# Layer one of a two-layer graph network: a fourth edge tile fetched by TensorE per three turns, and ScalarE's row shares regrouped

## The chip, the cores and the metric

The kernel runs on one core of a Trainium2 chip. The metric is device time in microseconds, from the start of the program to its end. The time before is the median of three runs; one further execution was recorded by the hardware profiler, and all views below are of that one.

## The reference, cut to what matters

A graph of 3125 nodes (160 channels each: 64 scalars and 32 vectors of three components) and 103125 edges sorted by their destination. Two layers, one after the other:

```
h = relu(layernorm(x));  x = x + layer0(h, edges);  h = relu(layernorm(x));  x = x + layer1(h, edges)
layer0: per edge  hid = silu(edge_scalars @ fc_w1 / 8);  w = hid @ fc_w2 / 8      # 224 weights of its own
        message = products of w, the source node's row h[src] and edge_attr (1 + 3 numbers)
        agg = segment_sum(message, dst);  out = agg @ lin2 (+ self term, gates)
layer1: the same shape without weights of an edge's own: out = relu(segment_sum(f(h[src], edge_attr), dst) @ W)
```

What matters here is that for each edge the 640-byte row of its source node has to be brought from the table of rows to the place where the products read it.

## The kernel before, in words

Edges are taken in tiles of 128 (one a partition), 7 tiles to a group, 4 groups (u = 0 to 3) to a turn. There are 116 groups, which are 29 turns. After two leading turns the turns go in periods of three (p = 0, 1, 2); eight of the nine periods are one loop on the hardware (`stages`), the ninth is written out, as the leading turns are. GpSimd's program is written out whole. In what follows "layer one" is the first layer, index 0 in the code (`own_weights`).

Each engine has its own program and they meet at semaphores. For a group, in layer one:

- **GpSimd** gathers the source rows, one indirect DMA a tile (`gather`, L704). It may begin a tile's slot in `g` when the products of the same group a turn earlier are done, so it can be up to a turn ahead.
- **TensorE** in stage o: `edge_weights(o)` (L956, 14 matmuls in two halves; it waits for ScalarE's `silu` of the group and, half by half, for the products of the group before), `hidden(o+1)` (L942), `aggregate(o-1)` (L988, 56 matmuls), and in stage 1 of a turn also `lin2` (L1013). All of it is in the order of the program.
- **ScalarE** in stage o: `silu(o+1)` (L728), in stage 1 also `copy` of what lin2 made (L734), and then its share of the rows that are fetched one by one.
- **VectorE** in stage o: `select(o)` (L802, L806), `products(o)` (L852, L858, L866; 3.9 us), `turn(o-1)` (L877; the one of group 0 waits for lin2), and in stages 2 and 3 two additions each to the accumulator (L891).

Not every tile is gathered by GpSimd. In layer one, of the 84 tiles of a period:

- Three (tile 6 of group 2 of each turn) are **fetched by TensorE**. VectorE compares the 128 wanted node numbers with all 3200 (`compare`: a cast, L819, and the comparison, L824, at the end of stage 3, for the next turn). TensorE multiplies the 25 matrices that come out by the node rows in SBUF (`find`, L1003, 25 fp32 matmuls that the profile counts as 50, at the head of stage 1) into a half bank of `sums` (`found_at`) that group 0's aggregate also uses. ScalarE copies the result to its slot in `g` (`put`, L745, at the head of stage 1). The aggregate of group 0 waits for that copy (`found_copied`).
- Two (tile 6 of group 3 at p = 0 and p = 1) are **fetched row by row**: 128 small DMAs each, with node numbers read into registers 12 at a time (`fetch_rows`, L609 the load, L612 the DMAs). SyncE fetches the first, ScalarE the second, spread over the twelve stages of a period by `SHARES`. ScalarE issues a stage's share at the end of the stage.

So GpSimd gathers 79 tiles a period in layer one. Which tile is fetched where is set by `PICKED`, `MORE_AT` and `PICK_ROWS`. Layer two has the same parts with other counts, and neither its tables nor its shares are touched.

Of the kernel before, what the change touches and what calls it, by code (L numbers as in the profile page):

```python
# [29 lines left out]
ACT = mybir.ActivationFunctionType  # L30
# [53 lines left out]


PICKED = ((2,), (0, 2))
MORE_AT = ((), (0,1,2))
PICK_ROWS = ((2,), (0, 1, 2))

PERIOD = 3  # L90
LEAD = ITERS % PERIOD
# [1 line left out]
assert LEAD == PERIOD - 1  # L93
ROW_TILES = (2, 2)
PARTS = (48, 48, 32)
SHARES = ((12,) * 8 + (12, 12, 8, 0),) * 2
AT_ONCE = 12
assert all(sum(n) == P for n in (PARTS, *SHARES))
LOAD_CHECK = "a transfer with a computed address is checked against the table's end"
# [2 lines left out]
def build(nc, x, node_vec, src_idx, src_rows0, src_rows1, src_by_row, node_id, dst_idx, edge_sh, edge_feat, ident, iota, lin_sc, lin_sc_scale,  # L102
# [7 lines left out]
    with ctx:  # L110
# [381 lines left out]
        def edge_layer(layer):  # L492
# [44 lines left out]
            def pick_after(o, s, p, ahead):  # L537
# [4 lines left out]
                    return then.index(u), nxt  # L542
                return None

            def fetched(p, s, u):

                return u in picks_of(p) and not (own_weights and s is not None and s >= GROUPS - UNROLL)
# [175 lines left out]
            def scalar(act):  # L723
                def silu(f, o, s):
                    act.wait_ge(hid_done, UNROLL * f + (o + 1))
                    if s is None or s >= 2:
                        act.wait_ge(w_done, 2 * UNROLL * f + (2 * o - 2))
                    nc.scalar.activation(hid[:, o % 2, :], hid_ps[:], ACT.Silu,  # L728
                                         scale=float(S_CH) ** -0.5).then_inc(silu_done, 1)

                def copy(f, end):

                    act.wait_ge(lin2_done, f + end)
                    nc.scalar.activation(lin_out, lin_ps, ACT.Copy).then_inc(lin2_copied, 1)  # L734

                def put(f, p, e, u, i, nxt, first):

                    act.wait_ge(found, pick_number(f, p, e, i, nxt) + 1)
                    if not first:
                        free = UNROLL * nxt + u + 1 - UNROLL  # L740
                        if own_weights:
                            act.wait_ge(prod_done, 2 * UNROLL * f + 2 * free)
                        else:
                            act.wait_ge(agg_done, UNROLL * f + free)
                    nc.scalar.activation(g[:, slot(-1, u, TILES - 1), :], found_at[:, i, 0:D], ACT.Copy).then_inc(found_copied, 1)  # L745

                def row_part(f, it, o, s, p, e, k):

                    if ROW_TILES[layer] < 2 or o >= UNROLL or p < -1 or (p == PERIOD - 1 and s is not None):
                        return  # L750
                    part = (p + 1) % PERIOD
                    tile = e if part else e + 1
                    n = part * UNROLL + o
                    shares = SHARES[layer]
                    a, b = sum(shares[:n]), sum(shares[:n + 1])
                    if b > a == 0:
                        begin_rows(act, 1, f, tile, p >= 0)
                    fetch_rows(act, mybir.EngineType.Activation, 1, a, b)
                    if b > a and b == P:
                        load_by_row(act, 1, k + 1)  # L760

                def stage(f, it, o, s, p, e, k):
                    if own_weights:
                        if s == GROUPS - 1:
                            nc.scalar.activation(acc[1][:, 1, :], zero[0:ROWS[1], :].to_broadcast([ROWS[1], ACC_W]),
                                                 ACT.Copy).then_inc(acc1_clear, 1)
                        if o == 1:
                            if fetched(p, s, 2):
                                put(f, p, e, 2, 0, 0, s == 1)
                            else:  # L770
                                act.sem_inc(found_copied, 1)
                    else:
                        if s == 0:
                            put(f, p, e, 0, 0, 0, True)
                        if pick_after(o, s, p, 1):
                            put(f, p, e, (o + 1) % UNROLL, *pick_after(o, s, p, 1), s is not None and s + 1 < UNROLL)
                    if own_weights:
                        if s == 0:
                            silu(f, 0, 0)
                        if s is None or s + 1 < GROUPS:  # L780
                            silu(f, o + 1, None if s is None else s + 1)
                    if o % UNROLL == own_weights and (s is None or s >= UNROLL):
                        copy(f, 1 if o >= UNROLL else 0)
                    row_part(f, it, o, s, p, e, k)

                if ROW_TILES[layer] == 2:
                    load_by_row(act, 1, 0)
                with passes(act) as r:
                    stages(act, r, stage, GROUPS + 2)
                    if ROW_TILES[layer] == 2:  # L790
                        rows_end(act, 1, r)

            def vector(dve):
# [17 lines left out]
                def compare(f, p, e, u, i, nxt, fresh):  # L811


                    m = pick_number(f, p, e, i, nxt)
                    if i == 0:
                        dve.wait_ge(named_in[layer], 16 * f + (16 * nxt + 16))
                    if i or not fresh:
                        dve.wait_ge(match_done, m)
                    nc.vector.tensor_copy(wanted, named[:, pick_rows.index(u), :]).then_inc(named_read, 1)  # L819
                    dve.wait_ge(named_read, m + 1)  # L820
                    if not fresh:
                        dve.wait_ge(found, m if own_weights else m - 1)
                    wide = [P, NT, P]
                    nc.vector.tensor_tensor(match[layer][i], wanted.unsqueeze(1).to_broadcast(wide),  # L824
                                            node_id_sb[:].unsqueeze(2).to_broadcast(wide),
                                            ALU.is_equal).then_inc(match_done, 1)

# [65 lines left out]
                def stage(f, it, o, s, p, e, k):  # L893
# [3 lines left out]
                    if s is None or s < GROUPS:  # L897
                        select(f, it, o, s)
                        if pick_after(o, s, p, 2):
                            compare(f, p, e, (o + 2) % UNROLL, *pick_after(o, s, p, 2), s is not None and s + 2 < UNROLL)  # L900
                        if s == GROUPS - 2:
                            accumulate(f, it, range(UNROLL), 0)
                        if own_weights:
                            products(f, it, o, 0, s, p, e)
                            if tiles_of(s) == TILES:
                                products(f, it, o, 1, s, p, e)
                            if o == UNROLL - 1 and s != GROUPS - 1:
                                if s == GROUPS - 1 - UNROLL:
                                    dve.wait_ge(named_in[layer], 16 * f + 32)
                                    dve.sem_inc(named_read, 1)  # L910
                                    dve.sem_inc(match_done, 1)
                                else:
                                    compare(f, p, e, 2, 0, 1, False)
                    if s is None or 1 <= s <= GROUPS:
                        turn(f, o - 1, None if s is None else s - 1)
                    if s == GROUPS:
# [16 lines left out]
            def tensor(pe):  # L933
# [27 lines left out]
                def aggregate(f, it, o, s, p, e):  # L961
# [2 lines left out]
                    if s is None or s >= 2:  # L964
                        pe.wait_ge(turn_done, UNROLL * f + (o - 1))
                    if own_weights and o == 0 and fetched(p, s, 2):
                        pe.wait_ge(found_copied, f + 1)
                    if o % UNROLL == 1 and (s is None or s >= UNROLL):

                        pe.wait_ge(lin2_copied, f)  # L970
# [25 lines left out]
                def find(f, p, e, i, nxt, first=False):  # L996


                    if own_weights and not first:
                        pe.wait_ge(turn_done, UNROLL * f - 1)  # L1000
                    pe.wait_ge(match_done, pick_number(f, p, e, i, nxt) + 1)
                    for t in range(NT):
                        last = nc.tensor.matmul(found_at[:, i, 0:D], match[layer][i][:, t, :], H[:, t, :],  # L1003
                                                start=(t == 0), stop=(t == NT - 1))
                    last.then_inc(found, 1)

# [11 lines left out]
                def stage(f, it, o, s, p, e, k):  # L1018
                    before = None if s is None else s - 1
                    if not own_weights:  # L1020
                        if s == 0:
                            find(f, p, e, 0, 0)
                        if pick_after(o, s, p, 1):
                            find(f, p, e, *pick_after(o, s, p, 1))
                    elif o == 1:
                        if fetched(p, s, 2):
                            find(f, p, e, 0, 0, s == 1)
                        else:
                            pe.sem_inc(found, 1)
                    if own_weights:  # L1030
                        if s == 0:
                            hidden(f, 0, 0)
# [366 lines left out]
```

## Time and profile before

| what | value |
|---|---|
| median of 3 runs | 1930.11 us (1929.91 to 1932.04) |
| the profiled execution: its own time, its span | 1931.31 us, 1929.5 us |
| layer one, by the trace | from about 45 to 1001 us |
| TensorE matmuls, weight loads (share of the span) | 92%, 81% |
| VectorE, ScalarE, GpSimd | 71%, 9%, 73% |
| granted TensorE clock, mean | 0.965 |
| chain of waits: largest shares | GpSimd 43%, TensorE 25%, issue 17%, ScalarE's queue 6% |

A share is an average over the head, two layers and the part between them. The chain of waits is followed back from the last instruction; a long stretch of one engine in it says that this engine set the time there. Spans of GpSimd are rough. "Issue" before an instruction is time in which its engine waited for nothing that the profile shows.

### The profile page before, as it was taken

The numbers are of one execution on the slowest core, as the hardware profiler recorded it, in microseconds if no ns is written. First come the engines' busy times: TensorE is split into PE (matmuls) and PEld (weight loads), VectorE is DVE, ScalarE is ACT, GpSimd is POOL, SyncE is SP. The second block draws the span as 40 slices with busy tenths as digits, with TensorE's granted clock in tenths as the row PEclk, the third lists the DMA queues.
The fourth block names the chain that finished last, engine by engine and source line by source line (L and its number), as shares of the span: only waits on it lengthen the run. The fifth ranks groups of instructions, "written<-read, shape, count | busy, mean of one in ns | idle before, by whom it ended". The sixth has DMA issues, their size and how long they took to land.

```text
span 1929.5 us, 58852 instructions
## 1 busy us (share of the span) xinstructions
PE 1774.4 (92%) x16896; PEld 1557.2 (81%) x16896; DVE 1371.1 (71%) x2793; ACT 175.4 (9%) x402; POOL 1403.6 (73%) x1496
## 2 busy tenths in 40 slices
PE   6999898988988889889885999999999999999998
PEld 4767676766767667677655999999999999999998
DVE  6888787878787887788878566656566665666654
ACT  5100000001010001010122000000000000000000
POOL 2777777777777777777755777777777777777774
PEclk9999999999999999999977999999999999999999
DMA  6333333334333443334323333232232323323233
GB/s 240 103 104 105 105 105 104 106 94 116 94 106 104 103 107 103 106 94 115 102 62 91 76 74 76 73 76 77 72 77 72 77 72 77 74 75 76 74 75 92
DMA packets 112842, 180.07 MB, mean 93 GB/s; under 512 B 31064, under 2 KB 80496, under 8 KB 112352
## 3 DMA queue, kind: packets, MB, share of 16 engines
q0 software_dynamic: 70224, 119.94, 25.2%
q1 hardware_dynamic: 35288, 53.34, 8.8%
q10 hardware_dynamic: 6968, 2.93, 0.7%
q8 instruction: 108, 1.77, 0.4%
q14 instruction: 254, 2.08, 0.3%
HBM read 169.95 MB, written 6.14 MB: 91 GB/s over the span
## 4 chain that ended last, share of the span: by engine, by line
POOL 43%; PE 25%; issue 17%; ACTq 6%; DVE 4%; DMA 2%; ACT 1%; DVEq 0%; POOLq 0%
POOL g L704 43%; PE sums L1003 8%; PE sums L988 6%; ACTq L612 5%; PE w_ps L956 5%; PE hid_ps L942 3%; PE sums L1013 2%; DMA g<-node_table 1%; DMA g<-node_table,src 1%; DVE work L858 1%; ACTq L609 1%; ACT work L728 1%; PE w_ps L481 1%; DVE work L852 1%; ACT lin_sb L734 0%
## 5 line engine op out<-in xcount | busy, mean ns | idle before, releaser
L704 POOL DMA_INDIRECT g<-node_table,src x1463 | 1389.0, 949 | 476.5 <-issue 460.8
L1003 PE MATMUL w_ps<-H,work 128*128 128x160 f32 x2900 | 403.5, 299 | 1.5 <-issue 1.5
L1003 PEld LDWEIGHTS w_ps<-H,work 128*128 128x128 f32 x2900 | 397.1, 190 | 1.7 <-issue 1.7
L858 DVE TENSOR_TENSOR work<-w_ps,g 128x384 f32<-128x384 f32 (+3 forms) x693 | 297.6, 457 | 69.7 <-PE w_ps L956 38.3
L956 PE MATMUL w_ps<-fc_sb,work 64*128 64x224 f32 x1612 | 226.2, 387 | 97.1 <-ACT work L728 57.2
L877 DVE STREAM_TRANSPOSE turned<-sums 128x160 f32<-128x160 f32 x232 | 79.4, 342 | 322.9 <-PE sums L1013 225.1
L988 PEld LDWEIGHTS sums<-work,sel 128*32 128x32 f32 x6448 | 200.4, 112 | 110.7 <-issue 70.4
L956 PEld LDWEIGHTS w_ps<-fc_sb,work 64*128 64x128 f32 x1612 | 174.6, 196 | 130.7 <-issue 63.9
L806 DVE TENSOR_TENSOR sel<-mixed,sh 128x896 f32<-128x896 f32 x232 | 251.4, 1084 | 26.6
L988 PE MATMUL sums<-work,sel 128*32 128x160 f32 x6448 | 249.9, 306 | 0.0
L992 PE MATMUL sums<-g,sel 128*128 128x160 f32 x1612 | 237.3, 301 | 9.7 <-DMA g<-node_table,src 9.6
L992 PEld LDWEIGHTS sums<-g,sel 128*128 128x128 f32 x1612 | 224.7, 190 | 12.8 <-DMA g<-node_table,src 12.3
L824 DVE TENSOR_TENSOR work<-mixed,node_id_sb 128x3200 f32<-128x3200 f32 x58 | 202.5, 3491 | 4.5
L1003 PE MATMUL sums<-H,acc 128*128 128x160 f32 x1400 | 197.5, 301 | 0.0
L1003 PEld LDWEIGHTS sums<-H,acc 128*128 128x128 f32 x1400 | 191.1, 190 | 7.9 <-issue 7.9
L824 DVE TENSOR_TENSOR acc<-mixed,node_id_sb 128x3200 f32<-128x3200 f32 x55 | 192.0, 3492 | 4.1
L1003 PE MATMUL w_ps<-H,acc 128*128 128x160 f32 x1350 | 187.8, 299 | 0.0
L1003 PEld LDWEIGHTS w_ps<-H,acc 128*128 128x128 f32 x1350 | 184.2, 190 | 0.0
L852 DVE TENSOR_TENSOR work<-w_ps,g 128x256 f32<-128x256 f32 x462 | 155.7, 377 | 0.0
L942 PE MATMUL hid_ps<-feat,fc_sb 128*128 128x512 f32 x232 | 147.5, 721 | 1.5 <-issue 1.5
L1013 PE MATMUL sums<-turned,big_sb 128*80 128x128 f32 (+1 forms) x1044 | 128.0, 278 | 0.9 <-DVE turned L877 0.9
L1013 PEld LDWEIGHTS sums<-turned,big_sb 128*80 128x80 f32 (+1 forms) x1044 | 118.9, 158 | 8.8 <-issue 7.0
(85 smaller groups left out, 647.4 us busy)
## 6 DMA issues: line engine op xcount, KB each, us to landing
g<-node_table SPq DMA_DIRECT2D x2304, 0.6 KB
g<-node_table ACTq DMA_DIRECT2D x2304, 0.6 KB
feat<-edge_feat_dram SPq DMA_DIRECT2D x60, 512.0 KB
g<-node_table,src POOLq DMA_INDIRECT x1463
named<-src_rows_dram SPq DMA_DIRECT2D x30, 192.0 KB
X<-x_dram SPq DMA_DIRECT2D x5, 400.0 KB, 6.4
node_table<-H SPq DMA_DIRECT2D x5, 400.0 KB, 2.7
named<-src_rows_dram SPq DMA_DIRECT2D x30, 64.0 KB
```

What stands on the lines that cost most here:

```text
L612: eng.dma_start(g[k:k + 1, to, :], table[layer][bass.ds(node, 1), :]).then_inc(row_landed[i], 16)
L704: nc.gpsimd.indirect_dma_start(out=g[:, slot(p, u, j), :], out_offset=None, in_=table[layer], in_offset=bass.IndirectOffsetOnAxis(ap=src[: ...
L806: nc.vector.tensor_tensor(sel[:, o % 2, 0:n, :].rearrange("p t (k n) -> p t k n", k=4), hot[:, 0:n, :].unsqueeze(2).to_broadcast([P, n, 4, ...
L824: nc.vector.tensor_tensor(match[layer][i], wanted.unsqueeze(1).to_broadcast(wide), node_id_sb[:].unsqueeze(2).to_broadcast(wide), ALU.is_e ...
L852: return nc.vector.tensor_tensor(blocks(at), w[:, :, h * S_CH:(h + 1) * S_CH].rearrange("p t (m c) -> p t m c", m=2), rows[:, :, 0:S_CH].r ...
L858: nc.vector.tensor_tensor(blocks(at), w[:, :, 2 * S_CH + j * V_CH:2 * S_CH + (j + 1) * V_CH].unsqueeze(2).to_broadcast([P, n, m, V_CH]), r ...
L942: nc.tensor.matmul(hid_ps[:], fc1_sb[:], feat[:, half, within * HID:(within + 1) * HID], start=True, stop=True).then_inc(hid_done, 1)
L956: last = nc.tensor.matmul(w_ps[:, h, part[2 * h + j] - a, 0:W_N], hid[at, o % 2, (2 * h + j) * P:(2 * h + j + 1) * P], fc2_sb[at, :], tile ...
L988: last = nc.tensor.matmul(sums[at, o % 2, 0:width].rearrange("p (m n) -> p m n", n=WIN), sel[:, o % 2, j, at], row, tile_position=(0, k * ...
L992: last = nc.tensor.matmul(sums[:, o % 2, 0:D], sel[:, o % 2, j, :], g[:, slot(p, o % UNROLL, j), :], **first_last)
L1003: last = nc.tensor.matmul(found_at[:, i, 0:D], match[layer][i][:, t, :], H[:, t, :], start=(t == 0), stop=(t == NT - 1))
L1013: last = nc.tensor.matmul(lin_ps[:, r, :].rearrange("p (u n) -> p u n", n=WIN), big[:, m, r * rows_of:(r + 1) * rows_of], turned_all[:, :, ...
```

## The change

- `MORE_AT` and `PICK_ROWS` of layer one: in turns with p = 1, tile 6 of group 0 is also fetched by TensorE. GpSimd gathers 78 tiles a period. The named rows that are loaded each turn are now two tiles' (128 KB after 64 KB).
- For it, VectorE makes a second comparison in the turn before (p = 0), in stage 2 behind `products(2)`; the one for group 2 stays in stage 3. TensorE's second find stands at the head of stage 3 of that turn, and ScalarE's second `put` in the same stage. The aggregate of group 2 waits for that copy. Both finds use the same comparison buffer and the same half bank.
- ScalarE's shares in layer one are 8, 20, 8, 8 in the four stages of turns with p = 2 and p = 0, and 10, 20, 10, 0 with p = 1 (before: 12 each, and 12, 12, 8, 0). In stage 1, and in stage 3 of p = 0, the share is issued at the head of the stage, ahead of `put` and of `silu`.

```diff
-MORE_AT = ((), (0,1,2))
-PICK_ROWS = ((2,), (0, 1, 2))
+MORE_AT = ((1,), (0, 1, 2))
+PICK_ROWS = ((0, 2), (0, 1, 2))
-SHARES = ((12,) * 8 + (12, 12, 8, 0),) * 2
+SHARES = ((8, 20, 8, 8) * 2 + (10, 20, 10, 0), (12,) * 8 + (12, 12, 8, 0))
...
+            def more_next(p):
+                return own_weights and p >= -1 and (p + 1) % PERIOD in more_at
...
                 def stage(f, it, o, s, p, e, k):          # ScalarE
+                    finds = own_weights and (o == 1 or (o == UNROLL - 1 and more_next(p)))
+                    if finds:
+                        row_part(f, it, o, s, p, e, k)
...
                             if fetched(p, s, 2):
-                                put(f, p, e, 2, 0, 0, s == 1)
+                                put(f, p, e, 2, picks_of(p).index(2), 0, s == 1)
...
+                        if o == UNROLL - 1 and more_next(p):
+                            put(f, p, e, 0, 0, 1, False)
...
-                    row_part(f, it, o, s, p, e, k)
+                    if not finds:
+                        row_part(f, it, o, s, p, e, k)
...
                             products(f, it, o, 0, s, p, e)            # VectorE
                             if tiles_of(s) == TILES:
                                 products(f, it, o, 1, s, p, e)
+                            if o == UNROLL - 2 and more_next(p):
+                                compare(f, p, e, 0, 0, 1, False)
...
-                        pe.wait_ge(found_copied, f + 1)            # TensorE, aggregate
+                        pe.wait_ge(found_copied, pick_number(f, p, e, picks_of(p).index(2)) + 1)
+                    if own_weights and o == UNROLL - 2 and more_next(p):
+                        pe.wait_ge(found_copied, pick_number(f, p, e, 0, 1) + 1)
...
                     if own_weights and not first:             # TensorE, find
-                        pe.wait_ge(turn_done, UNROLL * f - 1)
+                        pe.wait_ge(turn_done, UNROLL * f + (1 if nxt else -1))
...
                         if fetched(p, s, 2):                        # TensorE, stage
-                            find(f, p, e, 0, 0, s == 1)
+                            find(f, p, e, picks_of(p).index(2), 0, s == 1)
                         else:
                             pe.sem_inc(found, 1)
+                    elif o == UNROLL - 1 and more_next(p):
+                        find(f, p, e, 0, 1)
```

## Rows read from the trace of the kernel before

**Rows 1.** Groups of instructions, 100 to 950 us: count, busy us, mean ns, idle before.
```profile
L704 POOL DMA_INDIRECT g<-node_table,src x679 | 643.6, 948 | 207.2 <-issue 202.9 <-DVE work L852 4.3
L1003 PE MATMUL sums<-H,acc 128*128 128x160 f32 x1300 | 183.5, 301 | 0.0
```

**Rows 2.** Chain that ended last, 200 to 1003 us: start, length, what.
```profile
204.29 2.67 DMA g<-node_table,src
...
436.32 0.61 ACT work L728
...
979.78 2.51 DMA g<-node_table,src
```

**Rows 3.** Busy us by stretch: span, PE, PEld, DVE, ACT, POOL, then clock, DMA.
```profile
400.00:450.00 50.00, 42.79 (x510) 32.39 (x511) 40.47 (x98) 4.87 (x9) 37.79 (x41) 0.93 0.39 102
```

**Rows 4.** Timeline of TensorE, a turn of p = 0: start, length, what, idle before.
```profile
411.50 1.77 PE L956 MATMUL w_ps<-fc_sb,work 64*128 64x224 f32 x14 [3.24 <-issue]
...
416.30 7.06 PE L1003 MATMUL sums<-H,acc 128*128 128x160 f32 x50
423.28 1.78 PE L956 MATMUL w_ps<-fc_sb,work 64*128 64x224 f32 x14
...
426.05 2.11 PE L988 MATMUL sums<-work,sel 128*32 128x160 f32 x56
428.09 1.99 PE L1013 MATMUL sums<-turned,big_sb 128*96 128x128 f32 x16
430.00 1.78 PE L956 MATMUL w_ps<-fc_sb,work 64*128 64x224 f32 x14
...
437.04 2.93 PE L956 MATMUL w_ps<-fc_sb,work 64*128 64x224 f32 x14 [2.17 <-ACT work L728]
...
448.29 7.06 PE L1003 MATMUL sums<-H,acc 128*128 128x160 f32 x50
```

**Rows 5.** Timeline of VectorE, the same turn, and the next period's loop end.
```profile
430.18 0.35 DVE L877 STREAM_TRANSPOSE turned<-sums 128x160 f32<-128x160 f32 x1 [1.93 <-PE sums L1013]
...
438.68 0.88 DVE L858 TENSOR_TENSOR work<-w_ps,g 128x384 f32<-128x384 f32 x2
...
441.96 0.61 DVE L852 TENSOR_TENSOR work<-w_ps,g 128x192 f32<-128x192 f32 x2
...
442.80 3.49 DVE L824 TENSOR_TENSOR acc<-mixed,node_id_sb 128x3200 f32<-128x3200 f32 x1
...
514.56 0.40 DVE L802 TENSOR_TENSOR mixed<-mixed,rel 128x224 f32<-128x224 f32 x1 [3.31 <-issue]
```

**Rows 6.** Timeline of ScalarE and its queue in layer one.
```profile
423.47 0.30 ACT L745 ACTIVATE g<-sums 128x160 f32<-128x160 f32 x1 [6.78 <-PE sums L1003]
...
448.25 0.60 ACT L728 ACTIVATE work<-hid_ps 128x512 f32<-128x512 f32 x1 [5.40 <-issue]
449.38 4.93 ACTq L612 DMA_DIRECT2D g<-node_table  x12
...
468.93 3.12 ACTq L612 DMA_DIRECT2D g<-node_table  x8
```

**Rows 7.** Timeline of ScalarE's queue in layer two: two shares in one piece.
```profile
1209.79 10.74 ACTq L612 DMA_DIRECT2D g<-node_table  x24
...
1240.91 9.01 ACTq L612 DMA_DIRECT2D g<-node_table  x20
```

**Rows 8.** Timeline of TensorE: four of layer one's 28 finds.
```profile
114.01 7.06 PE L1003 MATMUL sums<-H,acc 128*128 128x160 f32 x50
...
217.67 7.06 PE L1003 MATMUL sums<-H,acc 128*128 128x160 f32 x50
...
909.70 7.06 PE L1003 MATMUL sums<-H,acc 128*128 128x160 f32 x50
...
941.17 7.06 PE L1003 MATMUL sums<-H,acc 128*128 128x160 f32 x50
```

**Rows 9.** Timeline of VectorE: layer one's last additions.
```profile
999.63 1.29 DVE L891 TENSOR_TENSOR acc<-acc,lin_sb 96x64 f32 x4 [2.17 <-ACT lin_sb L734]
```

More of the change, by code:

```diff
@@ L744, in put @@
                             act.wait_ge(agg_done, UNROLL * f + free)
-                    nc.scalar.activation(g[:, slot(-1, u, TILES - 1), :], found_at[:, i, 0:D], ACT.Copy).then_inc(found_copied, 1)
+                    nc.scalar.activation(g[:, slot(-1, u, TILES - 1), :], found_at[:, 0 if own_weights else i, 0:D],
+                                         ACT.Copy).then_inc(found_copied, 1)
                 def row_part(f, it, o, s, p, e, k):
@@ L823, in compare @@
                     wide = [P, NT, P]
-                    nc.vector.tensor_tensor(match[layer][i], wanted.unsqueeze(1).to_broadcast(wide),
+                    nc.vector.tensor_tensor(match[layer][0 if own_weights else i], wanted.unsqueeze(1).to_broadcast(wide),
                                             node_id_sb[:].unsqueeze(2).to_broadcast(wide),
@@ L912, in stage @@
                                 else:
-                                    compare(f, p, e, 2, 0, 1, False)
+                                    compare(f, p, e, 2, 1 if more_next(p) else 0, 1, False)
                     if s is None or 1 <= s <= GROUPS:
@@ L999, in find @@
                     if own_weights and not first:
-                        pe.wait_ge(turn_done, UNROLL * f - 1)
+                        pe.wait_ge(turn_done, UNROLL * f + (1 if nxt else -1))
                     pe.wait_ge(match_done, pick_number(f, p, e, i, nxt) + 1)
                     for t in range(NT):
-                        last = nc.tensor.matmul(found_at[:, i, 0:D], match[layer][i][:, t, :], H[:, t, :],
+                        last = nc.tensor.matmul(found_at[:, 0 if own_weights else i, 0:D], match[layer][0 if own_weights else i][:, t, :], H[:, t, :],
                                                 start=(t == 0), stop=(t == NT - 1))
```

## The prediction

> **What bounds the kernel now.** Begin with the chain of waits, cut to layer one, because the shares of the page average over two layers. Up to 204 us it still holds gathers that GpSimd issued; then none until the very end, at 979.78 [rows 2]. In between it goes from TensorE over ScalarE's row issue to `silu` and back to TensorE, with one pause of some 3 us a period, the end of the hardware loop ("issue", 3.24 us on TensorE, 3.31 on VectorE, once a period: [rows 4, 5]). So from 204 us on GpSimd doesn't set the time of layer one: the ring of TensorE, VectorE and ScalarE does.
>
> The groups of instructions show how close GpSimd is all the same: 679 gathers in 850 us are one each 1.252 us [rows 1], 79 a period are 98.9 us. The ring needs, by the finds [rows 8], (909.70 - 217.67) / 7 = 98.9 us a period, one of the seven without the loop's end. The two are balanced. Whatever makes GpSimd faster gains nothing unless the ring gets faster too, and what is added to the ring is paid.
>
> In the stretches TensorE's matmuls are busy 42.8 of 50 us, VectorE 40.5, GpSimd 37.8 at its full pace [rows 3]. None is full, so the order within a turn has to be read, from the timelines. I call F the start of the find in stage 1 and T the start of `turn(0)`, which waits for lin2. In the turn shown F = 416.30 and T = 430.18: **F to T is 13.88**. TensorE is solid in it: find 6.98, weights 1.71, hidden 1.06 (aggregate starts at F + 9.75), aggregate 2.04, lin2 1.91 [rows 4]. **T to the next F is 18.11** (448.29). The next two turns repeat this, the third with the loop's end in it; the three are 98.8 together.
>
> **The change part by part.**
>
> 1. GpSimd: one gather less a period, 1.25 us, nine times 11.3 us. It is off the ring, so 0 of it reaches the end. If the ring kept pace it would all be gained: that is the optimistic bound.
>
> 2. ScalarE's rows ahead of `put`, in all 27 turns that issue rows in stage 1. Now `put` starts when the find ends (423.47, F + 7.17: [rows 6]), long before aggregate(0) needs it at F + 9.75. After the change 8 rows (stage 0) and 20 rows (stage 1) stand between `silu(1)` and `put`. `silu(1)` can't start before hidden(1) is done, which is when aggregate(-1) starts, F - 2.0; say F - 1.9. From the start of a silu to the first row behind it 1.13 us (448.25 to 449.38), 8 rows 3.12 [rows 6], then 20 rows. Layer two's trace has such a piece: 20 rows in 9.01, 24 in 10.74, with the load of the second dozen numbers inside [rows 7]. Between 8 and 20 there is one more load: 10.74 less two dozens of 4.6 to 4.9 leaves 0.9 to 1.5, I take 1.3. Sum: -1.9 + 1.13 + 3.12 + 1.3 + 9.01 = F + 12.7, then 0.2 and the copy's 0.30: aggregate(0) starts at F + 13.3 instead of F + 9.75. **F to T becomes 17.4**, and 18.2 where p = 1 (30 rows, 0.78 more). Bounds: 16.9 (gap 0.9, silu at once) to 18.5. What could hide it is work on TensorE between hidden(2) and aggregate(0): there is none, and VectorE has finished `products(1)` and idles as well (it waits 1.93 now: [rows 5]).
>
> 3. The same regrouping pays back behind T. Now 12 rows follow the copy of lin2, `silu(3)` comes late and TensorE waits until 437.04 [rows 2, 4]; the dozen in stage 2 makes `silu(4)` late as well. With 8 rows in these stages both follow their hidden at once. Then VectorE limits: products(3) end at T + 12.4 (442.57: [rows 5]); the second half of the next weights starts there, 1.0, then hidden 1.06 and aggregate 2.04. **T to F becomes 16.6**, and with the loop's end 17.6 (TensorE's pause of 3.24 lies mostly beside VectorE's work). So a turn's regrouping costs 3.5 and gives back 1.5.
>
> 4. The fourth tile, in p = 0, nine times. VectorE's products(2) end at T + 5.7 (3.9 us from T + 1.8, as the products of rows 5). The second comparison follows, 442.80 + 3.49 less 442.57, so 3.7 us: done T + 9.4. TensorE has finished aggregate(1) at T + 4.6 and waits 4.8 us with everything else of its program queued behind the find: the weights of group 3, hidden and aggregate(2). Find T + 9.5 to 16.5, weights (3) to 18.2, hidden 19.25, aggregate(2) 21.3 (the copy is done at T + 17, ScalarE being free by then), weights of the next group 23.0, hidden 24.1, aggregate(3) 26.1. VectorE starts products(3) at T + 17.6 and ends them at T + 21.5, in time. **T to F in p = 0 becomes 26.1**, which is 9.5 more than part 3 gives. Bounds: 7.0, the find alone, if the comparison's wait were hidden; 11.8, wait and find, if nothing of the VectorE-limited 2.2 were absorbed. The find's half bank is free (`turn(0)` long done). The second named tile (64 KB more a turn) is loaded almost a turn ahead: 0.
>
> 5. TensorE's clock. The row behind the 2.17 us wait shows weights of 2.93 us against 1.78, and 6.44 us until the next weights' likely start against 4.81 (428.09 - 423.28): half rate, 1.2 instead of 2.4 GHz, in a stretch that was granted 0.93 on average [rows 3, 4]. Behind the 3.24 us pause it is at full rate. After the change there are four waits of 3.3 to 4.8 us a period. I take one slow stretch of 1.6 us more, bounds 0 and 6.4 (four).
>
> The Trainium skill's "TensorE: Matmul & The Clock Gate" (section on HAM oscillation) says that a kernel whose TensorE pauses again and again for other engines keeps falling back to half rate, each pause anew. The trace agrees in one place and not in the other; by that rule the sum would be at the 6.4 bound, some 43 us above mine.
>
> **The sum.** A period after: p = 0: 17.4 + 26.1 = 43.5 (before 32.0); p = 1: 18.2 + 16.6 = 34.8; p = 2: 17.4 + 17.6 = 35.0. Together 113.3 against 98.8.
> - Leading turn: +2.
> - First period (114.01 to 217.67 before, 103.7, still limited by gathers): 113.3, +9.6.
> - 217.67 to 909.70 before, 692.0: 6 x 113.3 + 112.3 (no loop's end) = 792.1, +100.1.
> - The last period's p = 0 (909.70 to 941.17, 31.5): 43.5, +12.0.
> - The tail to 999.63 [rows 9]: put's delay +4.3, less the silu and gather waits that go (2.5 us of gather at 979.78), +1.
> That is +124.7, and 9 x 1.6 = 14.4 for the clock: +139. Layer two is as before. On the profiled execution's own 1931.3 us that gives 2070.4; the median is 1.2 us lower, so 2069, rounded **2070 us**.
>
> **The rivals.**
>
> A. GpSimd is the bound and the ring has room. For it: GpSimd issues without pause, TensorE's weight loads fill only 32.4 of 50 us [rows 3]. Against it: no gather in the chain between 204 and 980. By this 11.3 us less: 1919. The Trainium skill, "Perfetto Trace Analysis", Identifying the Most-Contended Engine, judges TensorE's headroom by the share of weight loads, not of matmuls; 32.4 of 50 reads as room for a find of 7 us, and the result would be this rival's. I give it little, as order and not capacity sets this ring.
>
> B. Slower, but by the fourth tile alone: rows ahead of `put` cost nothing because ScalarE starts them earlier or issues them faster than layer two's rows say. It decides if 28 rows take under 11 us. Then the turns gain up to 1.5 and the tile costs 7 to 9.5: between 9 x 9.5 - 27 x 1.5 = +45 and 9 x 9.5 = +86, 1976 to 2017.
>
> C. More than forecast: each long wait is followed by half rate, and the slow weights delay VectorE too: 125 + 58 = +183, 2114.
>
> D. The change doesn't do what it says: the extra find stands in a turn in which it saves nothing, or both effects fall beside each other. Time within 0.2% of before.
>
> **How the numbers follow.** Forecast 0.70 (own range 2045 to 2100), B 0.14, C 0.08, A 0.06, D 0.02. The range reaches from inside B to C: 2000 to 2115. Faster by over 0.2% 0.05 (A), within 0.2% 0.03, slower 0.92; 0.2% is about what a measurement of this kernel can tell from no change.
>
> **What would show it.** In the profile after: finds of 7 us, 37 instead of 28, and in p = 0 a second one 27 us after the first with a TensorE idle of 4.8 us ahead of it, released by VectorE's comparison; `put` at F + 12.9, not F + 7.2, and aggregate(0) released by ScalarE with over 3 us idle; no wait of the weights for `silu` in stage 3; GpSimd with real waits for products; layer one's period 113 to 119 us; layer two unchanged at some 928 us. Wrong if aggregate(0) follows hidden(2) without a gap, if the second find starts right behind aggregate(1), or if the chain in layer one is GpSimd's.

## The result, and the profile after

The changed kernel takes 2169.7 us in the median of ten runs (2148.8 to 2190.8) against 1931.1 (1929.7 to 1935.5): a ratio of 1.121, 95% interval 1.118 to 1.124. The ratio compares the means of fast runs; two of the ten, 2186.1 and 2190.8, lie over 1.5% above the fastest and are left out of it. The forecast was 2070 with a range of 2000 to 2115. So the direction and the place were right and the size was not: 239 us instead of 139, outside the range.

The profiled execution has a span of 2166.2 us and a mean granted clock of 0.933 (0.965 before). All of the difference lies in layer one. GpSimd's first gather of layer two starts at 1030.76 us before and at 1267.69 after; that is 236.9 later, and the span is 236.7 longer. From the page of the changed kernel, part 1 and three groups of part 5 (line numbers moved: the find is L1018, the aggregate L1003, the weights L969, `put` L749, `silu` L732, the row DMAs L616):

```profile
PE 1891.5 (87%) x17346; PEld 1668.8 (77%) x17346; DVE 1402.6 (65%) x2811; ACT 175.0 (8%) x411; POOL 1392.1 (64%) x1487
...
L708 POOL DMA_INDIRECT g<-node_table,src x1454 | 1377.6, 947 | 710.3 <-issue 440.0
...
L1003 PE MATMUL sums<-work,sel 128*32 128x160 f32 x6448 | 283.0, 333 | 127.6 <-ACT g L749 127.6
...
L1018 PE MATMUL sums<-H,acc 128*128 128x160 f32 x1850 | 282.8, 316 | 42.7 <-DVE acc L835 42.7
```

Nine gathers fewer and nine finds more (1850 matmuls for 1400, at 50 a find), as the change says. GpSimd, which hardly waited in the middle of the layer before (4.3 us for products in 850 us, [rows 1]), is now held back. The aggregate, which never waited for `put`, waits 127.6 us for it. Its 6448 matmuls are busy 283 us instead of 250, and a find's mean matmul takes 316 ns instead of 301 [rows 1]: the same instructions, slower.

Among the longest waits of layer one after, 200 to 1200 us (engine and line, what it waited for, total us, times, longest):

```profile
POOL g L708 <- DVE work L863: 240.5, 60, 11.6
DVE turned L888 <- PE sums L1028: 201.6, 24, 12.5
ACT g L749 <- DVE work L863: 195.6, 14, 14.2
ACT g L749 <- issue: 172.5, 10, 18.2
```

ScalarE's `put` comes 14 us after its last instruction, 18 where p = 1; the releaser named there (`DVE work`) was long done, it is the issue of rows that the time goes into. VectorE waits up to 12.5 us for lin2, where it waited 1.93 [rows 5].

TensorE in p = 0, from F at 497.09 us, which answers to [rows 4]:

```profile
497.09 7.06 PE L1018 MATMUL sums<-H,acc 128*128 128x160 f32 x50
504.08 1.78 PE L969 MATMUL w_ps<-fc_sb,work 64*128 64x224 f32 x14
505.79 1.13 PE L955 MATMUL hid_ps<-feat,fc_sb 128*128 128x512 f32 x2
510.15 3.96 PE L1003 MATMUL sums<-work,sel 128*32 128x160 f32 x56 [3.23 <-ACT g L749]
514.04 2.79 PE L1028 MATMUL sums<-turned,big_sb 128*96 128x128 f32 x16
...
526.39 8.51 PE L1018 MATMUL sums<-H,acc 128*128 128x160 f32 x50 [4.76 <-DVE acc L835]
...
544.43 7.06 PE L1018 MATMUL sums<-H,acc 128*128 128x160 f32 x50
```

The reader sees both forecast waits at their places: aggregate(0) starts at F + 13.1 behind `put` (13.3 forecast), and the second find waits 4.76 us for the comparison (4.8 forecast). The reader also sees what the sum had too small: the aggregate takes 3.96 us instead of 2.11, lin2 2.79 instead of 1.99, the second find 8.51 instead of 7.06. Each stands behind a wait. The granted clock says the same (the third number from the end of these lines, whose columns are those of [rows 3]). The first stretch is that of [rows 3], which was granted 0.93. The second is the slow aggregate of the turn shown, which ran at half rate, and the third is an aggregate and lin2 at full rate in the turn before:

```profile
400.00:450.00 50.00, 41.98 (x419) 34.96 (x420) 27.81 (x71) 3.27 (x7) 23.41 (x26) 0.87 0.27 68
...
510.20:514.00 3.80, 3.80 (x56) 2.84 (x56) 0.00 (x0) 0.19 (x1) 2.89 (x4) 0.50 0.29 69
...
473.00:478.00 5.00, 4.68 (x80) 4.32 (x82) 0.55 (x2) 0.94 (x3) 3.77 (x5) 1.00 0.29 67
```

That third stretch stands behind a wait too:

```profile
473.32 2.11 PE L1003 MATMUL sums<-work,sel 128*32 128x160 f32 x56 [3.49 <-ACT g L749]
```

So a wait of this length is not always followed by half rate. Between 100 and 1100 us TensorE has 34 idle stretches of 3 us or more; the matmuls behind 31 of them are slow, and behind three, of 3.5 us each, they are not.

In the turns of p = 1 there is a second thing. ScalarE's rows after the change, p = 0 and then p = 1:

```profile
496.00 13.38 ACTq L616 DMA_DIRECT2D g<-node_table  x28
509.59 0.30 ACT L749 ACTIVATE g<-sums 128x160 f32<-128x160 f32 x1 [13.89 <-DVE work L863]
...
543.93 17.07 ACTq L616 DMA_DIRECT2D g<-node_table  x30
561.20 0.30 ACT L749 ACTIVATE g<-sums 128x160 f32<-128x160 f32 x1 [18.02 <-issue]
```

28 rows take the 13.4 us that the sum gave them. Two more rows take 3.7 us more, not 0.8. The chain of waits in that piece names where: the loads of numbers into registers, which took 0.7 to 1.2 us elsewhere.

```profile
547.79 2.90 ACTq L613
...
555.73 2.03 ACTq L613
...
571.72 1.76 ACTq L613
```

The third stands in stage 2 of the same turn, behind the copy of lin2 and `silu`; only its end is on the chain, and the load as a whole takes 2.35 us from 571.13. These three are slow in each of the nine periods. They read the tile's node numbers from number 98, 110 and 118 on; all other loads, those of 10 numbers at number 88 too (1.17 us), begin at a multiple of four.

**The ring by its parts.** From the timelines, with F the start of a find in stage 1 and T the start of ScalarE's copy of lin2 (T by VectorE's turn is 0.1 later), means over the seven periods that end in a hardware loop's end, in us:

| | forecast | after | before |
|---|---|---|---|
| p = 0: F to T | 17.4 | 19.2 | 13.8 |
| p = 0: T to second find, to next F | 9.5 + 16.6 | 9.5 + 19.0 | 18.3 |
| p = 1: F to T, T to F | 18.2, 16.6 | 23.7, 17.0 | 13.8, 19.0 |
| p = 2: F to T, T to F (loop's end) | 17.4, 17.6 | 18.8, 19.7 | 13.8, 21.3 |
| period | 113.3 | 126.9 | 100.0 |

What has to be explained is 13.6 us a period more than the ring's forecast. The forecast's sum had added 1.6 of them for the clock, so it was short by 12.0 a period, 108 us in nine.

### The profile page after: what moved, and what is told of

It reads as the page before. It is cut to its first block, busy times and chain, and to the rows that moved or that the text cites. A ratio compares the mean times of both kernels' runs of the same rounds, so it can differ in the third digit from the quotient of the medians.

```text
span 2166.2 us, 59860 instructions
## 1 busy us (share of the span) xinstructions
PE 1891.5 (87%) x17346; PEld 1668.8 (77%) x17346; DVE 1402.6 (65%) x2811; ACT 175.0 (8%) x411; POOL 1392.1 (64%) x1487
## 4 chain that ended last, share of the span: by engine, by line
PE 34%; POOL 22%; ACTq 18%; issue 14%; DVE 9%; DMA 2%; ACT 1%; DVEq 1%; POOLq 0%
POOL g L708 22%; ACTq L616 12%; PE w_ps L1018 8%; PE sums L1003 6%; PE w_ps L969 5%; ACTq L613 5%; PE sums L1018 4%; PE sums L1028 4%; DVE work L869 3%; PE sums L1007 3%; PE hid_ps L955 3%; DVE work L863 2%; DVE acc L835 1%; ACT work L732 1%; DMA g<-node_table 1%
## 5 line engine op out<-in xcount | busy, mean ns | idle before, releaser
L1003 PEld LDWEIGHTS sums<-work,sel 128*32 128x32 f32 x6448 | 226.3, 122 | 236.3 <-issue 195.9
L1018 PE MATMUL w_ps<-H,work 128*128 128x160 f32 x2900 | 403.5, 299 | 1.5 <-issue 1.5
L1018 PEld LDWEIGHTS w_ps<-H,work 128*128 128x128 f32 x2900 | 397.0, 190 | 1.7 <-issue 1.7
L1003 PE MATMUL sums<-work,sel 128*32 128x160 f32 x6448 | 283.0, 333 | 127.6 <-ACT g L749 127.6
L1018 PE MATMUL sums<-H,acc 128*128 128x160 f32 x1850 | 282.8, 316 | 42.7 <-DVE acc L835 42.7
L1018 PEld LDWEIGHTS sums<-H,acc 128*128 128x128 f32 x1850 | 274.2, 203 | 53.9 <-DVE acc L835 45.6
L969 PE MATMUL w_ps<-fc_sb,work 64*128 64x224 f32 x1612 | 222.1, 378 | 48.9 <-DVE work L863 43.4
L1007 PE MATMUL sums<-g,sel 128*128 128x160 f32 x1612 | 236.9, 300 | 8.8 <-DMA g<-node_table,src 8.8
L969 PEld LDWEIGHTS w_ps<-fc_sb,work 64*128 64x128 f32 x1612 | 167.2, 191 | 87.2 <-DVE work L863 60.0
L835 DVE TENSOR_TENSOR acc<-mixed,node_id_sb 128x3200 f32<-128x3200 f32 x64 | 223.5, 3492 | 4.6 <-PE w_ps L1018 0.2
L1018 PE MATMUL w_ps<-H,acc 128*128 128x160 f32 x1350 | 187.9, 299 | 0.0
L1018 PEld LDWEIGHTS w_ps<-H,acc 128*128 128x128 f32 x1350 | 184.2, 190 | 0.0
L1028 PE MATMUL sums<-turned,big_sb 128*80 128x128 f32 (+1 forms) x1044 | 138.3, 291 | 0.9 <-DVE turned L888 0.9
L1028 PEld LDWEIGHTS sums<-turned,big_sb 128*80 128x80 f32 (+1 forms) x1044 | 129.2, 170 | 12.1 <-issue 10.6
L955 PE MATMUL hid_ps<-feat,fc_sb 128*128 128x512 f32 x232 | 136.6, 672 | 1.6 <-issue 1.6
```

The lines of the kernel that those rows point to most:

```text
L835: nc.vector.tensor_tensor(match[layer][0 if own_weights else i], wanted.unsqueeze(1).to_broadcast(wide), node_id_sb[:].unsqueeze(2).to_bro ...
L955: nc.tensor.matmul(hid_ps[:], fc1_sb[:], feat[:, half, within * HID:(within + 1) * HID], start=True, stop=True).then_inc(hid_done, 1)
L969: last = nc.tensor.matmul(w_ps[:, h, part[2 * h + j] - a, 0:W_N], hid[at, o % 2, (2 * h + j) * P:(2 * h + j + 1) * P], fc2_sb[at, :], tile ...
L1003: last = nc.tensor.matmul(sums[at, o % 2, 0:width].rearrange("p (m n) -> p m n", n=WIN), sel[:, o % 2, j, at], row, tile_position=(0, k * ...
L1007: last = nc.tensor.matmul(sums[:, o % 2, 0:D], sel[:, o % 2, j, :], g[:, slot(p, o % UNROLL, j), :], **first_last)
L1018: last = nc.tensor.matmul(found_at[:, 0 if own_weights else i, 0:D], match[layer][0 if own_weights else i][:, t, :], H[:, t, :], start=(t ...
```

## The experiments

The theory taken into them: in layer one the ring of TensorE, VectorE and ScalarE sets the time; each part of the change adds its own wait to it; and the miss is TensorE's half rate behind the new waits and the slow loads at p = 1. Rivals: GpSimd's bound, a single cause for all of it, or a third loss. All ratios are to the kernel before, measured beside each run (medians 1927.5 to 1933.5).

### The fourth tile alone

```diff
-SHARES = ((8, 20, 8, 8) * 2 + (10, 20, 10, 0), (12,) * 8 + (12, 12, 8, 0))
+SHARES = ((12,) * 8 + (12, 12, 8, 0),) * 2
-                    finds = own_weights and (o == 1 or (o == UNROLL - 1 and more_next(p)))
+                    finds = False
```

> The fourth tile alone: the shares are 12 per stage again and issued at the end of the stage. Theory (the ring sets the time, the extra find and its wait for the comparison are paid in full): TensorE waits 4.75 us ahead of the second find, the find runs 8.5 to 10 us, F to T is back at 13.9, a period 108.3 instead of 98.9; less gain in the first, gather-limited period: +80 to +85, 2010 to 2017 us. Rival 1 (GpSimd is the bound once ScalarE's late copy is gone): 1919 us. Rival 2 (the tile is most of the loss, because its clock fall spreads over the turn): 2100 us.

Measured: 2026.4 us, ratio 1.050 (1.048 to 1.051). F to T is 13.8 again. The timeline of TensorE around the second find:

```profile
573.70 2.11 PE L1003 MATMUL sums<-work,sel 128*32 128x160 f32 x56
580.57 9.88 PE L1018 MATMUL sums<-H,acc 128*128 128x160 f32 x50 [4.75 <-DVE acc L835]
590.38 1.78 PE L969 MATMUL w_ps<-fc_sb,work 64*128 64x224 f32 x14
```

The wait and the slow find are there without the row shares. The time is 9 us over the expectation's upper end. A period takes 111.0 instead of 108.3: T to F in p = 0 is 28.9, 10.6 more than before, where 9.4 had been expected, and in p = 1 it is 19.8 with the old shares, 0.8 more than before. The gather that was taken from GpSimd gives nothing back: the rival of 1919 us is out, and so is a single cause, since this is 97 of 239 us.

### The row shares alone

```diff
-MORE_AT = ((1,), (0, 1, 2))
-PICK_ROWS = ((0, 2), (0, 1, 2))
+MORE_AT = ((), (0, 1, 2))
+PICK_ROWS = ((2,), (0, 1, 2))
```

> The regrouped rows alone: three tiles per period are fetched by TensorE as before, shares 8, 20, 8, 8 and 10, 20, 10, 0, in stage 1 ahead of the copy. Theory (the copy is late by 2.7 to 7 us in each turn, and TensorE runs the aggregate and lin2 behind it at half rate, +2.5 us): a period of 116.7 us, 2075 to 2095 us. Rival (only the wait costs, as the prediction had it, half rate being rare): a period of 103.8, some 1976 us.

Measured: 2065.8 us, ratio 1.070 (1.069 to 1.072): 136 us over before, a little under the expectation, far from the 1976 us of waits alone. 97 + 136 = 233 against 239: the two parts add, to within 6 us. The larger part of the loss has nothing to do with the tile. At p = 1, on TensorE:

```profile
511.46 1.13 PE L955 MATMUL hid_ps<-feat,fc_sb 128*128 128x512 f32 x2
520.06 3.96 PE L1003 MATMUL sums<-work,sel 128*32 128x160 f32 x56 [7.47 <-ACT g L749]
523.95 2.99 PE L1028 MATMUL sums<-turned,big_sb 128*96 128x128 f32 x16
```

### TensorE kept busy in its waits

```diff
+                def keep_busy(bank, n):
+                    for _ in range(n):
+                        nc.tensor.matmul(sums[:, bank, 256:384], ident_sb[:], ident_sb[:], start=True, stop=True)
...
                     elif o == UNROLL - 1 and more_next(p):
+                        pe.wait_ge(turn_done, UNROLL * f + 1)
+                        keep_busy(0, 20)
                         find(f, p, e, 0, 1)
...
+                        if o == 1 and fetched(p, s, 2) and (s is None or s >= UNROLL):
+                            pe.wait_ge(turn_done, UNROLL * f)
+                            keep_busy(1, 30 if p == 1 else 13)
```

> The changed kernel, with matmuls of the identity that nothing reads in TensorE's waits: 13 (30 where p = 1) ahead of the aggregate of group 0, 20 ahead of the second find. They should end before the wait does. Theory (the aggregate of 3.96 us and lin2 of 2.8 us behind the wait are slow because TensorE was idle): aggregate back at 2.1, lin2 at 2.0, find at 7.06, about 2.5 us x 27 + 2 us x 9 + 1.5 us at the loop's end less: 2080 to 2100 us. Rival (they are slow for another reason, as the DMA traffic of the rows or ScalarE's access): both stay as they are, 2165 us or more.

Measured: 2102.9 us, ratio 1.089 (1.086 to 1.091): 67 us less, although TensorE does several hundred matmuls more. The clock's mean is 0.978. The same stretch of a turn (p = 2), with the added matmuls at L1013:

```profile
568.48 1.12 PE L955 MATMUL hid_ps<-feat,fc_sb 128*128 128x512 f32 x2
569.44 3.06 PE L1013 MATMUL sums<-ident_sb 128*128 128x128 f32 x26
573.21 2.11 PE L1003 MATMUL sums<-work,sel 128*32 128x160 f32 x56 [0.70 <-ACT g L749]
575.25 1.99 PE L1032 MATMUL sums<-turned,big_sb 128*96 128x128 f32 x16
```

`put` is as late as before and the aggregate starts as late; it takes 2.11 us instead of 3.96. Likewise the second find takes 7.06. The granted clock of this aggregate and lin2:

```profile
573.30:577.00 3.70, 3.70 (x72) 3.45 (x71) 0.00 (x0) 0.14 (x1) 2.79 (x4) 1.00 0.30 71
```

It was 0.50 over the slow aggregate of the changed kernel. Nothing else was changed, so half rate (1.2 instead of 2.4 GHz) behind idle stretches is shown as the cause of the slow matmuls, and worth 67 us net here. With it removed the forecast's parts are met: F to T 17.7 and 17.3 for p = 0 and 2 (17.4), the second find at T + 9.5 and the next F 16.6 behind it (9.5 and 16.6). What still differs is p = 1 (21.8 and 18.2 for 18.2 and 16.6) and the loop's end (18.8 for 17.6).

### The comparison early

```diff
-                            if o == UNROLL - 2 and more_next(p):
+                            if o == 1 and more_next(p):
                                 compare(f, p, e, 0, 0, 1, False)
```

> The changed kernel, with the comparison for the fourth tile in stage 1 behind the products of group 1, where VectorE waits for lin2 anyway, instead of stage 2. Theory (the 4.75 us wait and the slow find behind it are the comparison's place): no wait ahead of the second find, which runs 7.06 us; 6.2 us x 9 less, 2113 us. Rival (VectorE's chain is as long either way and takes the place of the wait): 2160 to 2170 us.

Measured: 2103.7 us, ratio 1.093 (1.089 to 1.096): 66 us less, 9 more than expected. T to the second find is 4.7 instead of 9.5 and the next F 16.6 behind it instead of 19.0, 7.2 us nine times. F to T stays at 18.9: the 3.7 us of comparison lie in VectorE's wait for lin2. The price of the comparison was its place alone.

### A shorter piece of rows at p = 1, two ways

```diff
-SHARES = ((8, 20, 8, 8) * 2 + (10, 20, 10, 0), (12,) * 8 + (12, 12, 8, 0))
+SHARES = ((8, 20, 8, 8) * 2 + (8, 20, 8, 4), (12,) * 8 + (12, 12, 8, 0))      # first way
+SHARES = ((8, 20, 8, 8) * 2 + (12, 20, 8, 0), (12,) * 8 + (12, 12, 8, 0))     # second way
```

> The changed kernel with shares 8, 20, 8, 4 where p = 1 (before 10, 20, 10, 0). Question: why 30 rows took 17.1 us and 28 rows 13.4. Theory (it is the third load of numbers with that cut, 10 and 12 and 8): the copy of p = 1 at F + 12.6 as in the other turns, 3.7 us and less half rate nine times, 2130 to 2140 us. Rival (it is the place in the program, p = 1, where the load waits for something else): 28 rows there take about 16.3 us, 2160 us.

> The changed kernel with shares 12, 20, 8, 0 where p = 1 (10, 20, 10, 0): 32 rows ahead of the copy, in pieces of 12, 12 and 8. Theory 1 (it is the piece of 10 whose next load pauses): the piece takes 14.5 to 15 us, 2 us less than 30 rows took, 2145 to 2155 us. Theory 2 (any run of more than 28 rows pauses): 17.5 us or more, 2170 to 2180 us.

Measured: 2140.4 us (1.108, 1.104 to 1.111) and 2149.0 us (1.112, 1.110 to 1.115), both as the theory of the piece of 10 has it, the first at the upper edge of its range. The second way has two rows more than the changed kernel ahead of `put` and takes 2 us less for them:

```profile
539.26 15.10 ACTq L616 DMA_DIRECT2D g<-node_table  x32
554.57 0.30 ACT L749 ACTIVATE g<-sums 128x160 f32<-128x160 f32 x1 [15.84 <-issue]
```

Neither the number of rows nor p = 1 as a place makes the loads slow; the cut with the piece of 10 does. Every kernel with that cut has its three slow loads a period, 27 in all, and no kernel without it has one. Two readings of it are left. One is that the loads behind the piece of 10 are slow as such. The other is that a load is slow which does not begin at a multiple of four numbers. The third slow load follows a piece of 8, and the load of 10 numbers itself takes 1.17 us, which fits the second reading better, but no run separates the two.

The first way wins less than it could: F to T in p = 1 falls from 23.7 to 19.6, but T to F rises from 17.0 to 18.5, where the second way has 16.6.

### Both corrections together, two ways

```diff
-SHARES = ((8, 20, 8, 8) * 2 + (10, 20, 10, 0), (12,) * 8 + (12, 12, 8, 0))
+SHARES = ((8, 20, 8, 8) * 2 + (8, 20, 8, 4), (12,) * 8 + (12, 12, 8, 0))      # first, keep_busy(1, 13)
+SHARES = ((8, 20, 8, 8) * 2 + (12, 20, 8, 0), (12,) * 8 + (12, 12, 8, 0))     # second, keep_busy(1, 19) at p = 1
```

> The changed kernel with both corrections: TensorE kept busy by matmuls that nothing reads (13 ahead of every aggregate of group 0, 20 ahead of the second find), and shares 8, 20, 8, 4 where p = 1. What is left is the prediction's sum without its clock term, 1931 + 125 = 2056 us, and the half rate behind the loop's end, 1.6 us eight times: 2065 to 2078 us. Theory (the miss consists of half rate and of the pause in the load): in that range, which is also 2170 - 67 - 29 = 2074. Rival (part of the miss is a third thing, in VectorE's or TensorE's order): 2090 us or more.

> TensorE kept busy as before (19 matmuls ahead of the aggregate where p = 1), with the shares 12, 20, 8, 0 there: no piece of 10, and no row of the tile behind stage 2, which made the run with 8, 20, 8, 4 wait for that tile. Theory (the miss is half rate, the pause behind the piece of 10, and the loop's end): F to T in p = 1 is 19.0 instead of 21.8, T to F stays 17.0, the rest as with TensorE kept busy: 2103 - 25 = 2078 us. Rival (the kept-busy kernel has yet another loss that grows when this one goes, as with 8, 20, 8, 4): 2095 us or more.

Measured: 2099.2 us (1.088, 1.086 to 1.090), which is the rival's side, and 2085.6 us (1.079, 1.077 to 1.080; the kernel before was at 1933.5 beside this run, so it is about 2082 on the scale of the others), between the two. The first had a flaw of its own: the last four rows of the row-wise tile go out in stage 3, and VectorE waits for them in the same stage, and T to F in p = 1 is 20.5 where the second has 16.8. Waits of VectorE in the first, 300 to 1000 us:

```profile
DVE work L869 <- DMA g<-node_table: 10.9, 6, 2.1
```

There is no such line in the second (with TensorE kept busy and the changed kernel's shares the same wait is 0.3 to 0.4 us). By its parts the second has 17.3 + 9.5 + 16.6, 19.2 + 16.8, 17.5 + 20.5, 117.4 a period. Against the forecast, with 0.8 more for its 32 rows, 114.1: the loop's end is 2.9 of the 3.3 us left.

### The tile with everything in its better place

```diff
-SHARES = ((8, 20, 8, 8) * 2 + (10, 20, 10, 0), (12,) * 8 + (12, 12, 8, 0))
+SHARES = ((20, 8, 8, 8) * 2 + (20, 12, 8, 0), (12,) * 8 + (12, 12, 8, 0))
-                    finds = own_weights and (o == 1 or (o == UNROLL - 1 and more_next(p)))
+                    finds = False
-                            if o == UNROLL - 2 and more_next(p):
+                            if o == 1 and more_next(p):
```

> The fourth tile with its comparison in stage 1 behind the products of group 1, and shares 20, 8, 8, 8 (20, 12, 8, 0 where p = 1) at the end of each stage: the long share follows silu(1), beside TensorE's find, and ends ahead of it. Theory (all that was lost were places in the ring, not capacity): F to T 15.8 in p = 0 (VectorE's comparison ahead of turn(0)) and 13.9 else, T to F 19.3, 16.6 and 17.6 to 19: a period of 97 to 99 us against GpSimd's 97.7: 1920 to 1932 us. Rival (a fourth find of 7 us doesn't fit into TensorE's turn, whatever its place): 1960 us or more.

With the shares of before instead (12 each), and with 20, 8, 8, 4 at p = 1:

> The fourth tile with the comparison in stage 1 and the shares of before. Theory (two separate losses that add): the tile alone (2026 us) less what the comparison's early place gave in the changed kernel (66 us): 1958 to 1965 us. Rival (with the old shares the early comparison delays turn(0), and ScalarE's late silu then costs more): 1980 us or more.

> As the fourth tile with the comparison in stage 1 and the rows in stage 0 (1955 us), with shares 20, 8, 8, 4 where p = 1 instead of 20, 12, 8, 0. Theory (there the 12 rows still delayed silu, followed by half rate and a wait for the row-wise tile): a turn of p = 1 of 31 instead of 33.8 us, 1935 to 1945 us, still not under the kernel before, as the ring keeps 7 us of find for a gather of 1.25. Rival (VectorE's chain limits that turn): 1955 us.

Measured: 1954.9 us (1.014, 1.012 to 1.015), 1956.2 us (1.014, 1.013 to 1.016), 1965.2 us (1.020, 1.018 to 1.022). The first misses its expectation by 23 us and lies 5 us from its rival, that a fourth find doesn't fit: a period of 102, not 97 to 99, in which the loop's end takes 19.9 from T to F and p = 1 19.2. The second is 2 us under its range. The third went the wrong way, 10 us up instead of 10 to 20 down. In it VectorE waits 2.4 us for the tile fetched row by row, and on TensorE that makes an idle stretch which is followed by half rate:

```profile
489.49 1.86 PE L969 MATMUL w_ps<-fc_sb,work 64*128 64x224 f32 x6 [3.16 <-DVE work L863]
491.27 2.07 PE L955 MATMUL hid_ps<-feat,fc_sb 128*128 128x512 f32 x2
493.28 3.48 PE L1003 MATMUL sums<-work,sel 128*32 128x160 f32 x56
```

This does not tell the third from the first: there VectorE waits as long for that tile (14.7 us in seven waits, 200 to 900 us, against 13.3 in six). What differs is how often TensorE waits 3 us for products: 45.4 us in 25 waits against 28.2 in 15. Why is open.

The first is 27 us above the kernel before. So all but some 27 of the 239 us were places in the order and the cut of the rows, and a fourth tile fetched by TensorE still costs 1.4%.

### The better row shares without the tile

```diff
-SHARES = ((12,) * 8 + (12, 12, 8, 0),) * 2
+SHARES = ((20, 8, 8, 8) * 2 + (20, 12, 8, 0), (12,) * 8 + (12, 12, 8, 0))
```

(to the kernel before)

> The kernel before with shares 20, 8, 8, 8 (20, 12, 8, 0) alone. Theory (the ring loses 1.5 us a turn to rows ahead of silu; freed of it, it runs into GpSimd's 98.9 us a period, so hardly anything is gained): 1924 to 1930 us, and VectorE waits for gathers in the middle of the layer. Rival (ScalarE's rows were never on the ring): 1930 us with no such waits.

Measured: 1926.8 us, ratio 0.9998 (0.9989 to 1.0007): no difference. The waits of VectorE for gathers, 200 to 900 us, with these shares:

```profile
DVE work L858 <- DMA g<-node_table,src: 51.6, 57, 1.9
```

In the kernel before the same line reads 1.4 us, twice. The ring got faster, and GpSimd's 98.9 us a period took over at once. This is the balance that the prediction read from [rows 1, 8], shown from the other side. It also says how little the fourth tile could gain. 51.6 us in 700 us are 7.3 us of waiting a period, a find alone takes 7.06, and what it relieves GpSimd of is 1.25. By that count the tile would cost next to nothing; measured with the same shares, it makes a period of 102.0 us where this kernel has 99.0. VectorE has the comparison of 3.7 us to make besides, but where the 3 us go is not shown. No kernel tried here beats the one before.

## Why the prediction was right in place and wrong in size

- **What bounds the kernel**: right. The tile alone and the shares alone both slow it, the shares alone without the tile show GpSimd right beneath.
- **Part 1, the gather**: right as far as the runs show. GpSimd waits 240 us for products after the change, and the tile alone costs 97 us in spite of it.
- **Part 2, rows ahead of `put`**: right for p = 0 and 2 at full rate (17.7 and 17.3 for 17.4; the terms written down add to F + 13.2 for aggregate(0), not 13.3). Wrong for p = 1: 21.8 at full rate for 18.2. The step that failed is "30 rows, 0.78 more": with the piece of 10 the next two loads of numbers are 2.9 and 2.0 us long, 2.9 us more than the two take elsewhere. No such load was in the rows that I had; I took the load as independent of the cut. The forecast is missed by 3.6 us a period there, and the runs that changed the cut gave 17 to 29 us.
- **Part 3, what the regrouping pays back**: right for p = 0 (16.6), nearly for p = 1 (17.0; 16.6 without the piece of 10, whose third slow load stands there), wrong for the loop's end: 19.7 for 17.6, and 18.8 and 20.5 where TensorE was kept busy elsewhere. I took its pause as lying beside VectorE's work; a half rate stretch behind it remains (there the weights take up to 3.35 us), and the pause isn't always 3.24 but up to 4.2 in one of the runs.
- **Part 4, the fourth tile**: right. The second find at T + 9.5, the next F 16.6 behind it once the clock is full. The comparison cost the 4.8 us that it was priced at, and could be hidden.
- **Part 5, the clock**: the term that was mis-sized most. I took 1.6 us a period within 0 to 6.4. Keeping TensorE busy gave 67 us, 7 us a period. I read a single slow stretch behind a 2.17 us wait and a full-rate one behind 3.24, and took the likelier case to be the mild one. The same trace holds seven pauses at the loop's end, and behind three of them, 3.23 to 3.40 us long, the weights take 2.44 to 3.00 us instead of 1.77:

```profile
310.67 2.86 PE L956 MATMUL w_ps<-fc_sb,work 64*128 64x224 f32 x14 [3.23 <-issue]
...
607.78 3.00 PE L956 MATMUL w_ps<-fc_sb,work 64*128 64x224 f32 x14 [3.26 <-issue]
```

So the one row at full rate was not the rule. After the change 31 of 34 waits of 3 us and more were followed by slow matmuls; a wait and the half rate behind it add. This is the mechanism of rival C, whose 2114 was still short because it lacked the slow loads at p = 1 and the loop's end.

"TensorE: Matmul & The Clock Gate" of the Trainium skill, in its section on HAM oscillation, was weighed in the prediction and set aside for the mild case. The case told there is one of waits for DMA; in these traces waits for ScalarE and VectorE are followed by the same fall. The sum by that rule (6.4 us a period, 43 us above the forecast) was nearer: the runs here show 7. By the Trainium skill's "Perfetto Trace Analysis", Identifying the Most-Contended Engine, TensorE's share of weight loads (32.4 of 50 us before) left room for a find; the runs show a period longer by 11 us with the tile alone, and by 3 us with it in its best place.

By the terms, a period is 13.6 us over the ring's forecast: 7 for half rate, 3.6 for the piece of 10, and 3 for the loop's end and p = 1 behind T. Of the 7, 1.6 were in the sum. The range did reach to the clock's upper bound, by rival C. It failed because nothing in it stood for the loads and the loop's end: these 6.6 us a period are some 60 us, and the measured time lies 55 above the range.

## What to carry to other kernels

A ring of engines in program order is priced by places: the same comparison cost 4.75 us of wait and a slow find behind one group's products and next to nothing behind another's, and 20 row DMAs cost nothing beside a find and 3.5 us plus a slow aggregate ahead of the copy. When a wait is added to TensorE, price the matmuls behind it at half rate too. Where two bounds are balanced, moving work from one to the other pays only if the second has more room than the work takes there (7.06 us) and not just more than it took where it was (1.25 us). A row of the trace that shows a stretch at full rate behind a pause is one case; count the others of its kind before pricing by it.

## What the runs showed of the hardware

- Behind 31 of 34 idle stretches of 3.1 to 7.9 us TensorE's matmuls were slow in the changed kernel: 56 in up to 3.96 us instead of 2.11, a find in 8.5 to 10.1 instead of 7.06. Behind three stretches of 3.5 us they were not. Matmuls that nothing reads, put into the idle time, brought the granted clock from 0.50 to 1.00 and both groups back to full rate, and made the kernel 67 us faster.
- A load of 8 to 12 numbers into ScalarE's registers takes 0.7 to 1.2 us where it begins at a multiple of four numbers, and 2.9, 2.0 and 2.35 us where it begins at number 98, 110 and 118, in each of nine periods. All three come behind a piece of 10 in the same turn; whether that or the place of the first number is the cause is open.
- The end of a hardware loop cost TensorE 2.8 to 4.2 us of idle time, and behind three of the seven ends in the kernel before there was a slow stretch.
